# Paced loads, one batch of transposes per block, and a row-block end in a two-layer graph kernel

## The edit

- Loads of the beginning: rows of block 0 come in halves instead of quarters, and each further load is issued only after the load three places ahead has landed. `x` and the weights are laid out by partition on the host, so that each partition's piece is contiguous.
- Order of the beginning: `inc` of block 0 is built whole before the other work of VectorE; two parts of the low part of `x` go from VectorE to GpSimd; eight more transposes keep TensorE busy at the start; products of the first block are put in another order, and the transposes of `x1` leave the path ahead of the loop.
- Loop: all sixteen tiles of the next block and the two of `x1` (of two blocks before, no longer one) are turned in one batch between the two halves of a block's products. The projection of `h` goes behind the second half. VectorE and ScalarE take an order to match, `rdeg` has four columns, and one copy of the high part waits for the products of the block before.
- End: the last four pairs, no longer two, are multiplied node block by node block (`TAIL`). The projections of the last four blocks, and VectorE's and ScalarE's work on them, move behind them.

```diff
-            def load_part(b, i, n):
-                cs = slice(i * (N // n), (i + 1) * (N // n))
+                sp.dma_start(x1[:, q * QT:(q + 1) * QT, :], x[:, q * QT:(q + 1) * QT, :]).then_inc(x_in[q], 16)
+
+            def load_part(b, i):
+                cs = slice(i * HALF, (i + 1) * HALF)
...
-            for i in range(4):
-                load_part(0, i, 4)
+
+            load_part(0, 0)
+            load_part(0, 1)
             load_x(0)
+            sp.wait_ge(part_in[0][0], 16)
             load_x(1)
-            load_part(1, 0, 2)
-            load_part(1, 1, 2)
+            sp.wait_ge(part_in[0][1], 16)
+            load_part(1, 0)
+            sp.wait_ge(x_in[0], 16)
+            load_part(1, 1)
+            sp.wait_ge(x_in[1], 16)
             load_x(2)
+            sp.wait_ge(part_in[1][0], 16)
             load_x(3)
-            load_part(2, 0, 2)
-            load_part(2, 1, 2)
-            sp.dma_start(wt[:, :, :], wt_sa.rearrange("(c p) k -> p c k", p=P)).then_inc(wt_in, 16)
+            sp.wait_ge(part_in[1][1], 16)
+            load_part(2, 0)
+            sp.wait_ge(x_in[2], 16)
+            load_part(2, 1)
+            sp.wait_ge(x_in[3], 16)
+            sp.dma_start(wt[:, :, :], wt_sa).then_inc(wt_in, 16)
             sp.dma_start(a_col[:, :, :], a_cols).then_inc(a_in, 16)
-            sp.dma_start(w_f[:, :, :], w_cat.rearrange("(k p) c -> p k c", p=P)).then_inc(w_in, 16)
+            sp.wait_ge(part_in[2][0], 16)
+            sp.dma_start(w_f[:, :, :], w_cat).then_inc(w_in, 16)
+            sp.wait_ge(part_in[2][1], 16)
...
             scale_of(0)
+            pool.wait_ge(inc_done, through(0, 3))
             x_to_lo(0, 0)
             x_to_lo(0, 1)
             x_to_lo(1, 0)
+            scale_of(1)
             x_to_lo(1, 1)
             x_to_lo(2, 0)
-            scale_of(1)
+            x_to_lo(2, 1)
+            x_to_lo(3, 0)
             scale_of(2)
             rsqrt_of_var(0)
...
                 act.wait_ge(turn_done, through(b, i))
+                if b > 2 and i == 1:
+
+                    act.wait_ge(acc_done, b)
...
-            turned_x1_hi(0)
             for b in range(2, L):
                 split_hi(b, 1)
-                if b + 2 < NB:
-                    signs(b + 2)
+                if b == 2:
+                    signs(4)
                 x1_to_hi(b - 2)
-                split_hi(b + 1, 0)
-                h_to_hi(b - 2)
+                if b >= 3:
+                    h_to_hi(b - 3)
                 if b + 2 < NB:
                     positives(b + 2)
-                turned_x1_hi(b - 1)
+                turned_x1_hi(b - 2)
+                split_hi(b + 1, 0)
+                if b + 3 < NB:
+                    signs(b + 3)
...
+                if kp in (6, 7) and m < NP - 1:
+                    gate_pair(2 * g + kp - 6)
             for i in range(NG - 1, len(batches)):
                 final(i)
+                if i == NG:
...
+            count_part(0, 0)
+            count_part(0, 1)
+            count_sum(0)
             for i in range(4):
-                count_part(0, i, 4)
-            count_sum(0)
-            build_inc(0, 0)
-            build_inc(0, 1)
+                build_inc(0, i)
             split_lo(0, 0)
-            build_inc(0, 2)
+            count_part(1, 0)
+            count_part(1, 1)
+            count_sum(1)
             split_lo(0, 1)
-            build_inc(0, 3)
+            degree(0)
             split_lo(0, 2)
-            degree(0)
+            degree_inverse(0)
+            build_inc(1, 0)
             split_lo(0, 3)
-            degree_inverse(0)
-            count_part(1, 0, 2)
-            count_part(1, 1, 2)
-            count_sum(1)
-            x_to_lo(2, (1,))
-            build_inc(1, 0)
-            x_to_lo(3, (0, 1))
             build_inc(1, 1)
+            build_inc(1, 2)
+            x_to_lo(3, (1,))
+            count_part(2, 1)
             split_lo(1, 0)
-            build_inc(1, 2)
+            build_inc(1, 3)
             split_lo(1, 1)
-            count_part(2, 1, 2)
             count_sum(2)
-            build_inc(1, 3)
+            degree(1)
+            build_inc(2, 0)
             split_lo(1, 2)
-            degree(1)
             residual(0)
             degree_inverse(1)
+            split_lo(1, 3)
             layer_norm_stats(0)
-            split_lo(1, 3)
             layer_norm_moments(0)
-            build_inc(2, 0)
             build_inc(2, 1)
             normed(0)
             split_lo(2, 0)
             degree(2)
             degree_inverse(2)
-            turned_x1_lo(0)
+            residual(1)
+            build_inc(3, 0)
+            split_lo(2, 1)
+            build_inc(3, 1)
+            degree(3)
+            degree_inverse(3)
             for b in range(2, L):
-                build_inc(b + 1, 0)
-                split_lo(b, 1)
-                build_inc(b + 1, 1)
-                residual(b - 1)
-                degree(b + 1)
+                if b > 2:
+                    residual(b - 1)
+                    split_lo(b, 1)
                 layer_norm_stats(b - 1)
-                degree_inverse(b + 1)
                 layer_norm_moments(b - 1)
+                if b > 2:
+                    h_rest(b - 3)
+                turned_x1_lo(b - 2)
+                normed(b - 1)
+                if b + 2 < NB:
+                    build_inc(b + 2, 0)
                 split_lo(b + 1, 0)
-                normed(b - 1)
-                h_rest(b - 2)
-                turned_x1_lo(b - 1)
+                if b + 2 < NB:
+                    build_inc(b + 2, 1)
+                    degree(b + 2)
+                    degree_inverse(b + 2)
...
                 else:
-                    dve.wait_ge(e_used, NP - 1 + b % GB)
+                    dve.wait_ge(e_used, NP - TAIL + 1 + b % GB)
...
+                if kp in (6, 7) and m < NP - 1:
+                    gated_neighbours(2 * g + kp - 6)
...
             n = len(batches)
-            combine(NG - 1)
             for i in range(NG - 1, n):
-                sigmoid_sum(i)
-                if i + 1 < n:
-                    combine(i + 1)
-                moments(i)
+                combine(i)
                 if i > NG - 1:
                     finish(i - 1)
+                sigmoid_sum(i)
+                moments(i)
+                if i == NG:
+                    gated_neighbours(NB // 2 - 1)
             finish(n - 1)
         @block.tensor
...
                 last.then_inc(v_done, 1)
             pe.wait_ge(id1, 1)
-            keep_busy(46)
+            keep_busy(54)
             turn(0, 0)
             turn(0, 1)
+            turn(0, 2)
             first_products(0, "hh")
+            turn(0, 3)
+            first_products(1, "hh")
             first_products(0, "lh")
-            turn(0, 2)
             first_products(0, "hl")
-            first_products(1, "hh")
+            first_products(2, "hh")
             first_products(1, "lh")
-            turn(0, 3)
+            first_products(2, "lh")
             first_products(1, "hl")
-            first_products(2, "hh")
-            first_products(2, "lh")
+            turn(1, 0)
             first_products(3, "hh")
             first_products(3, "lh")
+            turn(1, 1)
             first_products(2, "hl")
-            turn(1, 0)
+            turn(1, 2)
+            inc_product(1, 0)
             first_products(3, "hl").then_inc(acc_done, 1)
-            turn(1, 1)
-            inc_product(1, 0)
-            turn(1, 2)
+            turn(1, 3)
             inc_product(1, 1)
-            turn(1, 3)
+            turn(2, 0)
             inc_product(1, 2)
+            inc_product(1, 3)
             score_weights()
-            turn(2, 0)
-            inc_product(1, 3)
-            turn_x1(0)
             turn(2, 1)
             for b in range(2, L):
                 inc_product(b, 0)
+                turn_x1(b - 2)
                 turn(b + 1, 0)
+                turn(b + 1, 1)
+                inc_product(b, 1)
                 project_h(b - 2)
-                inc_product(b, 1)
-                turn_x1(b - 1)
-                turn(b + 1, 1)
             def agg_pair(m):
                 g, kp = m // PG, m % PG
...
                 last.then_inc(g_done, 1)
             inc_product(L, 0)
+            turn_x1(L - 2)
+            inc_product(L, 1)
             project_h(L - 2)
-            inc_product(L, 1)
             turn_x1(L - 1)
             agg_pair(0)
             project_h(L - 1)
...
             turn_x1(L)
             agg_pair(2)
             project_h(L)
-            for m in range(NP - 2):
-                if m + LEAD < NP:
-                    agg_pair(m + LEAD)
+            for m in range(NP - TAIL):
+                agg_pair(m + LEAD)
                 exp_pair(m)
                 if m % PG in (5, 6):
                     b = GB * (m // PG) + 2 * (m % PG - 5)
                     project_g(b)
                     project_g(b + 1)
-            exp_ready(NP - 2)
```

(79 more changed lines are left out.)

## The computation

```python
def layer0(cur, m):
    head = (m > 0).astype(m.dtype)
    head = head / maximum(sqrt(sum(head * head, axis=-1)), EPS)
    inc = m + head
    return (inc @ cur) / sum(inc, axis=-1)

def layer1(x, adj, ...):
    attn_a = sigmoid(concat([adj @ x, x]) @ Wa.T + ba)      # attn_b alike, Wb and bb
    h = x @ W_sa
    scores = (h @ a_left)[:, None] + (h @ a_right)[None, :]
    e = where(adj != 0, exp(-leaky_relu(scores, 0.01)), 0)
    x_a = e / (sum(e, axis=1) + 1e-5) @ h
    x_b = adj @ (x @ W_gcnb) + b_gcnb
    return sigmoid(attn_a * x_a + attn_b * x_b)

x = layernorm(x + layer0(x, adj))
x = layernorm(x + layer1(x, adj, ...))
```

## Baseline

| | |
|---|---|
| median of 3 runs | 363.38 us (362.61 to 364.05) |
| profiled execution, own time | 364.65 us |
| profiled execution, span | 362.8 us |
| TensorE matmul busy | 341.5 us, 94% of the span |
| VectorE busy | 281.3 us, 78% |
| ScalarE busy | 263.8 us, 73% |
| GpSimd busy | 65.4 us, 18% |
| shares of the chain that ended last | PE 85%, DVE 7%, DMA 2%, issue 2%, ACT 2%, POOL 1% |

### Profiler output for the unedited kernel

One profiled execution on the slowest core, in us unless ns is written; L12 is line 12 of the kernel. 1 busy time (PEld: TensorE's weight loads), 2 busy tenths in 40 slices (PEclk: granted clock), 3 DMA queues, 4 the chain that ended last, 5 costly groups with the idle time before them and its releaser, 6 DMA issues.

```text
span 362.8 us, 6520 instructions
## 1 busy us (share of the span) xinstructions
PE 341.5 (94%) x2454; PEld 321.3 (89%) x2454; DVE 281.3 (78%) x502; ACT 263.8 (73%) x366; POOL 65.4 (18%) x111
## 2 busy tenths in 40 slices
PE   7669999999999999999999999999999999999980
PEld 7558999999999999988898989899989898989980
DVE  2789998788888888686788658977579876598456
ACT  1455988777888875678999849988869896699231
POOL 0633632332222223320000001100003000030003
PEclk9699999999999999999999999999999999999996
DMA  7943344307336500633533312432204431111001
GB/s 216 387 193 118 125 159 149 143 11 262 117 116 62 201 1 2 231 51 97 126 135 117 116 59 61 172 120 79 96 0 136 155 117 60 61 58 60 0 0 58
DMA packets 15454, 40.14 MB, mean 111 GB/s; under 512 B 3392, under 2 KB 7872, under 8 KB 13760
## 3 DMA queue, kind: packets, MB, share of 16 engines
q1 hardware_dynamic: 15424, 39.74, 33.8%
HBM read 37.63 MB, written 2.11 MB: 110 GB/s over the span
## 4 chain that ended last, share of the span: by engine, by line
PE 85%; DVE 7%; DMA 2%; issue 2%; ACT 2%; POOL 1%; SPq 0%; POOLq 0%; DVEq 0%
PE e_acc L854 15%; PE e_acc L855 15%; PE e_acc L856 15%; PE agg L854 8%; PE agg L856 8%; PE agg L855 8%; PE e_acc L849 4%; PE agg L849 4%; PE g_out L854 2%; PE g_out L856 2%; PE g_out L855 2%; DMA rows<-adj 2%; PE e_acc L891 1%; DVE pos L625 1%; PE g_out L866 1%
## 5 line engine op out<-in xcount | busy, mean ns | idle before, releaser
L856 PE MATMUL e_acc<-h_hi,e_lo 128*128 128x258 f32 x256 | 72.4, 283 | 0.0
L855 PE MATMUL e_acc<-h_lo,e_hi 128*128 128x258 f32 x256 | 72.4, 283 | 0.0
L854 PE MATMUL e_acc<-h_hi,e_hi 128*128 128x258 f32 x256 | 72.4, 283 | 0.0
L854 PE MATMUL e_acc<-x_hi,blk_hi 128*128 128x256 f32 x240 | 69.3, 289 | 0.0
L855 PE MATMUL e_acc<-x_lo,blk_hi 128*128 128x256 f32 x240 | 67.8, 282 | 0.0
L856 PE MATMUL e_acc<-x_hi,blk_lo 128*128 128x256 f32 x240 | 67.8, 282 | 0.0
L704 DVE TENSOR_TENSOR e_lo<-e,e_hi 128x1024 fp32r<-128x1024 f32 x32 | 39.2, 1224 | 19.4 <-ACT e_hi L470 19.0
L854 PE MATMUL agg<-ct_hi,x_hi 128*128 128x512 f32 x128 | 50.7, 396 | 0.9 <-DVE ct_lo L694 0.9
L856 PE MATMUL agg<-ct_hi,x_lo 128*128 128x512 f32 x128 | 50.5, 395 | 0.0
L855 PE MATMUL agg<-ct_lo,x_hi 128*128 128x512 f32 x128 | 50.5, 395 | 0.0
L855 PEld LDWEIGHTS e_acc<-h_lo,e_hi 128*128 128x128 f32 x256 | 48.4, 189 | 1.3
(11 more groups left out here) (102 smaller groups left out, 676.0 us busy)
## 6 DMA issues: line engine op xcount, KB each, us to landing
c<-adj_t SPq DMA_DIRECT2D x32, 512.0 KB, 3.3
rows<-adj SPq DMA_DIRECT2D x13, 1024.0 KB, 4.8
x<-x SPq DMA_DIRECT2D x4, 512.0 KB, 9.4
rows<-adj SPq DMA_DIRECT2D x4, 512.0 KB, 9.6
out<-z SPq DMA_DIRECT2D x3, 512.0 KB, 3.3
rows<-adj SPq DMA_DIRECT2D x4, 256.0 KB, 4.3
sl_rows<-sl_scratch SPq DMA_DIRECT2D x4, 256.0 KB, 5.1
w_f<-w_cat SPq DMA_DIRECT2D x1, 520.0 KB, 9.0
```

The source lines that it names most:

```text
L854: nc.tensor.matmul(dst, hi, mv_hi, start=start, stop=False)
L855: nc.tensor.matmul(dst, hi, mv_lo, start=False, stop=False)
L856: return nc.tensor.matmul(dst, lo, mv_hi, start=False, stop=stop)
```

## Measured

Run time went up by 1.1%.

The changed kernel takes 367.85 us (median of 5, 366.78 to 368.36) against 363.38 us: a ratio of 1.0111, interval 1.0087 to 1.0136. It is slower by 1.1%. The profiled execution took 368.36 us, the longest of the five; its span is 366.4 us, 3.6 us longer than that of before.

What follows compares the result with a forecast made beforehand. The prediction took TensorE to set the time in the loop, busy for all 20.00 us from 40 to 60 us. Its sum was 363.4 - 5 (beginning) - 3.5 (end) + 1 (loop waits), about 356 us, range 351.5 to 361.

Steps and rivals of the forecast that it cites:

- 5 us of lasting gain: Beginning: earlier rows and turning plus relief of VectorE, kept because TensorE is full afterwards; 5 us off the time.
- The first steps: Beginning: with three loads in flight the rows land some 3 us earlier, and turning comes at about 10.5 us.
- TensorE is full behind it: After the beginning: TensorE has no idle time, so 5 us of the gain there lasts.
- a term of 2 us: Beginning: two low parts leave VectorE and the first normalisation no longer holds the loop; about 2 us gained.
- by itself it should change little: Loop: the batch does the same products and transposes on TensorE, so it should change little; no size given.
- less 1 us: Loop: all of the next inc must be ready at once; 1 us taken off for waits of the first blocks.
- 4 us net: Beginning and loop together: 5 us of lasting gain less 1 us for waits of the first blocks.
- 3.5 us forecast: End: last block's z starts about when TensorE ends, at some 353.4 us instead of 356.97; a gain of 3.5 us.
- strongest way to the other side: Loop: tighter order of splits and builds stalls TensorE 1 us in each of 13 blocks, giving 368 us; chance of slower 0.07.

## Looking back

### Why the prediction was wrong

The prediction was 356 us; measured were 367.85. The main cause of the slowdown is the order of operations in the engines' programs that came with the batch, not the batch itself. The largest loss that one call took away: TensorE forms the score weights (`score_weights`, which ScalarE then copies) later than before, ScalarE still waits for them ahead of splitting block 2 into its high part, and TensorE then waits for that split. With that one call put earlier the ratio to the kernel before fell from 1.0111 to 1.0008. A second step, the low part of the next block taken ahead of the next `inc` on VectorE, is worth nearly as much, too near to rank the two (1.0015 alone). With both, the ratio was 0.993 (360.8 us), with batch, paced loads and new end all kept.

**The beginning: 5 us of lasting gain were forecast.** The first steps held in the trace: the rows land some 3 us earlier, and the chain enters the turning at 10.28 us (forecast 10.5, from 13.73). The forecast took 13.73 for the start of turning, though; four tiles had been turned from 12.05 on. Block 1's products begin 3.5 us earlier than before (24.68 against 28.17), and some 2.6 us were still there when block 2 had been turned, at 36.8 us. The step that failed is "TensorE is full behind it", by which any gain at the beginning is kept: TensorE waited twice, 2.77 us ahead of block 1's products and 2.66 us ahead of block 2's. The forecast looked at how busy VectorE was, and never followed ScalarE's order. ScalarE idled 4.32 us at the score weights, split block 2 at 37.30 although it was turned at 32.4, and counted the positive entries of block 3 behind that. TensorE came to the products of block 2 at 39.62, when they had begun at 39.39 before the change. The gain was gone.

**TensorE's clock stood nowhere in the forecast.** At both waits it fell from 2.4 to 1.2 GHz (granted clock 0.50 from 25 to 30 us and 0.66 on the mean from 40 to 45), and products stood 0.21 us apart instead of 0.12. At block 1 this cost 2.8 us: the same 32 operations took 6.7 us, and 3.9 at full clock with two low parts of `x` given back to VectorE. At block 2 half a block's products and the turning behind them cost 1.6 us more (4.1 us from 39.62 to 43.72 instead of 3.0, and about 0.2 each for x1 and for the first turning). "TensorE: Matmul & The Clock Gate" of the Trainium skill, section "Part 1: The HAM clock gate", says the same of the direction: the throttled state is the default, and activity releases it. The trace agrees as to the release: the granted clock was back at 1.00 from 31 and from 45 us on, behind stretches in which TensorE had been busy throughout.

**Moving two low parts of x from VectorE to GpSimd was forecast as relief, part of a term of 2 us.** It was none. One step of `inc` took VectorE 1.75 us beside GpSimd's operations and 0.74 without; with the two parts given back, VectorE did three parts in 1.81 us, where one had taken 1.75. The kernel with them given back took 365.97 us, ratio 1.0039. "SBUF — State Buffer" of the Trainium skill, section "SBUF: two separate sides", says that VectorE operations with two SBUF inputs and GpSimd operations that read SBUF lock one shared pair of ports for a whole instruction. The trace agrees: both slowed operations have two SBUF inputs, and the split, with one of its inputs in PSUM, took 0.68 us beside GpSimd and without. The way to the loss is VectorE's delay of 0.9 us at block 1's products, and the half clock of 2.8 us that came with the longer wait. How much of it is left once the two other steps are taken stays open: about 1 us (360.78 to 359.49), with overlapping intervals.

**The loop: "by itself it should change little", less 1 us.** The batch by itself costs nothing: with the score weights and the split moved the period is 8.44 us, as before. The changed kernel has 8.63. VectorE begins the `inc` of the block after next ahead of the split that TensorE needs next, and that `inc` waits for a scale that GpSimd computes behind its work for the normalisation. In block 4 the split ends at 59.1 us, the products start at 59.19. About 0.19 us in each of 11 blocks is 2.1 us; the wait for the same split at block 3 costs 0.9 us more.

**The sum of the first layer**: 0.2 us late at the first products of block 2 (39.62 against 39.39), then 1.6 us of half clock, 0.9 us of wait, 2.1 us of loop, and 0.2 us for one turning of x1 that the kernel before does ahead of that point: 5.0 of the 5.1 us that separate the ends of the first layer, 160.76 against 155.68. With the two steps taken and the two low parts given back it ends at 151.88, 3.8 us ahead of the kernel before, near the 4 us net that were forecast for it (5 less 1). So the gain could be had, but not in the order of the change.

**The end: 3.5 us forecast, 1.4 to 1.5 measured**, both in the trace and with the end alone put on the kernel before (362.6 against 364.0 us). The blocks do come free further apart, as forecast; the size was off. The forecast let the last block's z (the sum that goes into its last sigmoid) start 0.6 us behind TensorE's last product. It starts 2.1 us behind: VectorE takes it up only behind the statistics of the block before, and that block was itself late, because the gates of the last two blocks stand on VectorE between the second and the third of the four last blocks (355.70 to 357.76 us). That is 1.5 us. ScalarE's split of the last exponentials stands behind a copy that now waits for the last sums of `adj @ x1`, and TensorE waits 1.2 us for it; a gap of 0.6 us in front of the projections is gone. 3.5 - 1.5 - 1.2 + 0.6 is 1.4. These parts are read from the traces; none was run alone.

The prediction's strongest way to the other side, 368 us from stalls of 1 us in each of 13 blocks, met the time by luck and not the mechanism: 0.2 us a block, and single waits of 2.77 us and less ahead of blocks 1 to 3.

### What to carry to other kernels

When calls move in one engine's program, walk the programs of all the others: a call that stands further ahead in a consumer's order than its producer now does holds up everything behind it, however idle that engine is on the mean. A gain at the beginning counts only from the first point at which the bottleneck engine never waits again, so read the waits between the beginning and the full loop, where blocks 1 to 3 are, and price the clock behind each of them. A period that grows by 0.2 us with hardly a listed wait is found by asking which operation ends just as the first product of each block starts. Before work goes to another engine, look in the trace for the places where the two already run side by side: the 1.75 us of `inc` beside GpSimd stood in the trace of before.

### What the runs showed of the hardware

TensorE's half clock came at different points of a wait. At block 1 it began in the idle time itself (granted clock 0.58 from 24.0 to 24.5 us, the products start at 24.68), and a wait of 2.77 us cost 2.8 us a second time. At block 2 it came after the idle time was over: the products from 39.62 us ran 0.12 us apart until about 41.2 and then 0.21 apart, and a wait of 2.66 us cost 1.6 us a second time. With the wait at block 1 at 1.70 us the clock stayed at 1.00.

VectorE with two SBUF inputs took 1.75 instead of 0.74 us (`inc`, 128 x 512) beside GpSimd's subtraction, and two other steps of the same kind 1.34 and 1.17, so work moved to GpSimd was paid for on VectorE. With one input in PSUM it took 0.68 us beside GpSimd too.
